# Six middle batches of a fused MoE, attention and FP4 feed-forward kernel: from an engine loop to straight code

**Profiler page.** How to read it: one execution, slowest core, us unless ns; L and a number is a source line. 1 busy time by engine, 2 the same in 40 slices (tenths; PEclk the granted TensorE clock), 3 DMA queues, 4 the chain that set the end, 5 groups by cost and what they waited for, 6 DMA issues and landing times.

```text
span 1810.4 us, 32929 instructions
## 1 busy us (share of the span) xinstructions
PE 1635.8 (90%) x10100; PEld 1183.9 (65%) x10100; DVE 1335.4 (74%) x3809; ACT 809.5 (45%) x2164; POOL 176.1 (10%) x149
## 2 busy tenths in 40 slices
PE   3487899999999999989999999989999999998875
PEld 2275677767776767766776767766776767765553
DVE  3595678777787878867777777867777777877763
ACT  1112445454445444544445444545445444555540
POOL 1001100020001100020001100020011100020000
PEclk9699899999999999999999999999999999999997
DMA  6591000000000000000000000000000000000000
GB/s 178 87 136 38 13 1 4 4 16 4 4 4 17 1 4 5 4 17 4 4 4 17 2 4 5 4 17 5 4 4 17 2 4 5 4 4 5 4 4 6
DMA packets 24459, 30.08 MB, mean 17 GB/s; under 512 B 2815, under 2 KB 19239, under 8 KB 24263
## 3 DMA queue, kind: packets, MB, share of 16 engines
q1 hardware_dynamic: 21632, 23.86, 6.0%
q10 hardware_dynamic: 2054, 2.11, 0.4%
q0 software_dynamic: 576, 1.71, 0.3%
HBM read 18.23 MB, written 9.44 MB: 15 GB/s over the span
## 4 chain that ended last, share of the span: by engine, by line
PE 73%; issue 8%; DVE 7%; POOL 2%; ACT 2%; DVEq 0%; POOLq 0%; DMA 0%; ACTq 0%; SPq 0%
PE ring L1516 10%; PE probs_t L1625 9%; PE ring L1676 9%; PE scores L1615 8%; PE attn_out L1637 8%; PE ring L1527 6%; PE ring L1584 6%; PE ring L1659 5%; PE ring L1692 5%; PE attn_out L1645 3%; PE ring L1593 1%; PE ring L1685 1%; POOL sb_qss L1322 1%; ACT sb_late L1425 1%; POOL sb_x_tok L1308 1%
## 5 line engine op out<-in xcount | busy, mean ns | idle before, releaser
L1421 ACT ACTIVATE sb_late<-sb_late,sb_minus_max 128x512 f32<-128x512 f32 (+3 forms) x512 | 283.8, 556 | 160.8 <-DVE sb_minus_max L1908 159.0
L1908 DVE CUSTOM_DVE_ANT_0 sb_late<-scores,sb_toeplitz,sb_null_s 128x512 f32<-128x512 f32 (+3 forms) x512 | 268.1, 547 | 95.6 <-PE scores L1615 70.8
L1425 ACT ACTIVATE sb_late<-probs_t 128x512 f32<-128x512 f32 (+3 forms) x414 | 183.5, 443 | 246.9 <-PE probs_t L1625 221.3
L1625 PE MATMUL probs_t<-sb_ident,sb_late 128*128 128x128 f32 x1280 | 237.9, 284 | 40.7 <-ACT sb_late L1425 20.2
L1625 PEld LDWEIGHTS probs_t<-sb_ident,sb_late 128*128 128x128 f32 x1280 | 152.3, 141 | 122.7 <-issue 84.0
L1637 PE MATMUL attn_out<-sb_late,sb_values 128*64 128x256 f32 x1280 | 166.9, 390 | 9.2 <-ACT sb_late L1425 7.3
L1527 PE MATMUL ring<-sb_down_w,sb_hidT 128*128 128x256 f32 x640 | 153.7, 383 | 5.1 <-DVE sb_hidT L1799 5.1
L1322 POOL TENSOR_TENSOR sb_qss<-sb_qss,sb_minus_half 128x16 f32<-128x16 f32 x32 | 92.9, 2904 | 404.9 <-DVE sb_qss L1877 404.9
L1527 PEld LDWEIGHTS ring<-sb_down_w,sb_hidT 128*128 128x128 f32 x640 | 118.1, 192 | 21.6 <-DVE sb_hidT L1799 7.0
L1584 PE MATMUL ring<-sb_wq_w,sb_xnT 128*128 128x512 f32 x256 | 126.6, 641 | 0.7 <-DVE sb_q_low L1894 0.7
L1375 ACT ACTIVATE sb_hidT<-ring 128x512 f32<-128x512 f32 x80 | 47.9, 598 | 172.1 <-PE ring L1516 172.1
(11 more groups left out here) (242 smaller groups left out, 3042.1 us busy)
## 6 DMA issues: line engine op xcount, KB each, us to landing
bias_rows<-sb_xnT SPq DMA_DIRECT2D x1, 5120.0 KB, 53.9
sb_x_tok<-in_x_dram SPq DMA_DIRECT2D x8, 512.0 KB, 3.4
sb_toeplitz<-bias_rows SPq DMA_DIRECT2D x16, 256.0 KB, 5.0
out_dram<-sb_late SPq DMA_DIRECT2D x32, 128.0 KB, 1.7
sb_down_w<-in_L_cond_w_down_dram POOLq DMA_DIRECT2D x1, 1024.0 KB, 8.5
sb_wq_w<-in_L_cond_Wq_dram ACTq DMA_DIRECT2D x1, 1024.0 KB
sb_wout_w<-in_L_cond_Wout_dram ACTq DMA_DIRECT2D x8, 128.0 KB
sb_stage<-in_L_cond_w_gate_dram SPq DMA_DIRECT2D x2, 512.0 KB, 11.6
```

Source lines behind the costliest of these rows:

```text
L1421: act.activation(prob[:, n % 3, 0:width], prob[:, n % 3, 0:width], ACT.Exp, scale=-1.0, bias=minus_max[:, n:n + 1], accum_out=row_sum[:, n ...
L1425: copy_probs(act, q, n, lambda out, in_: act.activation(out, in_, ACT.Copy))
L1625: mm = pe.transpose(probs_t[:, j * P:(j + 1) * P], prob[:, n % 3, j * P:(j + 1) * P], ident[:, :])
L1908: dve.tensor_tensor_reduce(prob[:, n % 3, 0:width], scores[n % 2][:, 0:width], toeplitz[:, h, SEQ - width:SEQ], -1.0, null_s[:, t % 2, 1, ...
```

**Old kernel.**

| | us |
|---|---|
| median of three runs | 1815.32 (1814.75 to 1816.78) |
| the profiled execution's own time | 1812.23 |
| its span in the profile | 1810.4 |

**Computes.**

```python
# layer 0: 8 routed experts (top 2) + 2 shared ones, then a linear layer and LoRA, added to x
gp = _leaky(jnp.einsum('th,ehm->etm', x, w_gate))
up = jnp.einsum('th,ehm->etm', x, w_up)
y_all = jnp.einsum('etm,emh->eth', gp * up, w_down)
y = (y_sel * topk_w[..., None]).sum(1).reshape(b, s, h) + p
x = x + (y @ quantised_kernel + bias + (y @ a) @ b)
# layer 1: attention with 16 heads of 64, one shared key and value head, a null key,
# a bias that depends on the distance, causal and padding masks
sim = jnp.einsum('bhid,bjd->bhij', q, k) * SCALE + attn_bias
attn = jax.nn.softmax(jnp.where(mask, sim, neg), axis=-1)
out = ln(jnp.einsum('bhij,bjd->bhid', attn, v) @ Wout, g_out)
# a gated feed-forward layer with blockwise FP4 rounding of inputs and weights, added to x
h = jax.nn.silu(fp4_linear(out, w_gate)) * fp4_linear(out, w_up)
x = x + fp4_linear(h, w_down)
```

**Patch.** The loop over batches 1 to 6 is written out: the builder now plays the middle section six times with Python integers, so each engine gets six copies of its list, all waits are on constants, and addresses that came from the register become constants. The `WANTED` tables of two sections, batch 0 and the middle one, hold other numbers, so the order of the steps in these sections may differ. The steps themselves, their tiles and their buffers stay as they are. In the middle table nearly every number differs.

```diff
     {
-        "D": (32755, 43403, 52243, 76410, 96002, 124181, 140557, 143188, 30326, 83099,),
+        "D": (32755, 41838, 52243, 80318, 96563, 122026, 140557, 143188, 30326, 87007,),
...
     },
     {
-        "D": (152256, 179515, -33924, -13102, 321267, -175899, 281539, -105973, 259541, 234357,),
...
-        "DNr": (38249, 129357, 330929, 100364,),
...
+        "XB": (-479670,),
...
+        "XT": (157082,),
+        "XTr": (111275,),
     },
...
     start, before = 0, [0] * BANKS
     for plan, q, turns in zip(PLANS, (-1, 0, None, NB - 1, NB), (1, 1, NB - 2, 1, 1)):
         if q is None:
-            with eng.Fori(1, NB - 1) as b:
+            for b in range(1, NB - 1):
                 play(Section(plan, b, start, before, b - 1))
         else:
             play(Section(plan, q, start, before))
```

More of the change, by code:

```diff
@@ L260 @@
     {
-        "D": (32755, 43403, 52243, 76410, 96002, 124181, 140557, 143188, 30326, 83099,),
[L262 to L265, removed]
[8 rows of a table removed]
[L274 to L278, removed]
+        "D": (32755, 41838, 52243, 80318, 96563, 122026, 140557, 143188, 30326, 87007,),
+        "DE": (5702, 20659, 21295, 31166, 32094, 58065, 58557, 74784, 83547, 87541, 98099, 123688, 139192, 143568,
+               163070,),
+        "DN": (86994, 136419, 171843,),
+        "DNr": (84058, 136711, 171653,),
[8 rows of a table added]
+        "HTr": (86425, 134343, 160084,),
+        "KEEP": (-6004, -448, 88537, 157444,),
+        "KN": (162422,),
+        "KT": (170148,),
+        "KTr": (172083,),
         "KV": (158874,),
[L280 to L283, removed]
+        "KVr": (164352,),
+        "KX": (166496,),
+        "LN": (151129,),
+        "LN2": (51765, 87651, 149861,),
         "LNX": (154344,),
[6 rows of a table removed]
[6 rows of a table added]
         "MK": (-3155,),
[1 row of a table removed]
[1 row of a table added]
                161221,),
@@ L295 @@
         "NTr": (157694, 157894,),
[L296 to L309, removed]
+        "OE": (37206, 28754, 31144, 42327, 48201, 59577, 74200, 85183, 88587, 98316, 125120, 133108, 144318, 157144,
+               184540,),
+        "PV": (11058, 27066, 29067, 38430, 48678, 57620, 64841, 80456, 86489, 99448, 103106, 130638, 144286, 154244,
+               172319,),
@@ new lines @@
+        "Q": (166154, -1418, 53168, 92212,),
+        "QT": (176399, 177049, 13265, 14314, 61101, 63417, 124270, 100068,),
+        "QTr": (179558, 177699, 14278, 28224, 61801, 73552, 100240, 102635,),
+        "Qc": (164878, -1021, 55274, 90402,),
+        "Qe": (167350, 2199, 56972, 96563,),
+        "Qr": (174315, 8301, 85083, 98347,),
+        "Qs": (168480, 5425, 53845, 96744,),
+        "RB": (12055, 28324, 29350, 38025, 43294, 58576, 48519, 83610, 90936, 99790, 116466, 136619, 150732, 156714,
+               174789,),
@@ L310 @@
+        "RT": (5699,),
         "RTr": (13222,),
         "RW": (19737,),
[18 rows of a table removed]
-        "WNr": (45588, 65407, 136454,),
-        "WO": (46125, 84884, 136554,),
-        "WOr": (58307, 85904, 137416,),
[9 rows of a table removed]
[18 rows of a table added]
+        "WNr": (41563, 65407, 136454,),
+        "WO": (43453, 84884, 136554,),
+        "WOr": (58307, 85904, 137416,),
[9 rows of a table added]
         "XQ": (56344, 93643, 146616,),
-        "XQr": (53834, 95742, 147036,),
+        "XQr": (47856, 96303, 145915,),
         "XT": (2872,),
-        "XTr": (7942,),
+        "XTr": (7579,),
@@ L346 @@
     },
     {
-        "D": (152256, 179515, -33924, -13102, 321267, -175899, 281539, -105973, 259541, 234357,),
-        "DE": (-155270, 42924, -172607, 3803, 112003, 41214, -64786, -37866, 137094, 179041, 271394, -94424, -161694,
-               290403, 137368, 120640,),
-        "DN": (300582, -12415, 7434, -175957,),
-        "DNr": (38249, 129357, 330929, 100364,),
[8 rows of a table removed]
-        "HTr": (-8608, -84306, 162355, -89814,),
-        "KEEP": (13648, -64785, -104290, 48720,),
-        "KN": (456133,),
@@ L364 @@
[L364 to L371, removed]
[10 rows of a table removed]
-        "NTr": (149882, 277449,),
-        "OE": (130694, 123022, 441909, 453116, 208944, -98712, 426176, 164043, 239707, -54197, 242482, 145840, 127886,
-               3072, -175816, -81613,),
-        "PV": (141692, -115991, 254829, -114681, 232829, -90554, 160893, -9161, 177187, 308278, 305684, 308097, 96773,
-               138498, 297105, 333908,),
@@ L387 @@
-        "Q": (-175478, 87452, 345038, 310445,),
-        "QT": (-102565, -8110, 192642, 37507, 45283, 99341, -73570, 430157,),
-        "QTr": (-106459, 128943, 131472, -81938, 157098, 77544, 26933, 307428,),
-        "Qc": (187299, 238720, -67056, -17367,),
-        "Qe": (350577, 122580, 368466, 201511,),
-        "Qr": (127319, 21966, 113985, -113597,),
-        "Qs": (443887, 259991, -59015, -2571,),
-        "RB": (-91154, -228090, 116985, 17925, 16988, 243966, 453778, -4575, 2180, -42041, -87841, 168013, 113677,
-               260523, 119240, -72587,),
@@ L396 @@
-        "RT": (-90421,),
-        "RTr": (5804,),
[21 rows of a table removed]
-        "WNr": (267131, 187985, 460424, -51385,),
-        "WO": (-75160, 136744, 199539, 452925,),
-        "WOr": (-113193, 48177, 177222, -87395,),
[12 rows of a table removed]
-        "XQr": (-55035, -80805, -49225, 373781,),
-        "XT": (-9780,),
-        "XTr": (321454,),
+        "D": (172828, 348094, -352096, 119619, 619188, 88796, 601424, -459955, 84786, 173847,),
+        "DE": (-317291, -217500, -361382, 116802, -378868, 148191, -218899, 68917, 135631, 197331, 10552, 418680,
+               -144413, -355931, -174175, 16557,),
@@ new lines @@
+        "DN": (21630, -50742, 90727, 201652,),
+        "DNr": (78692, 262489, 739700, -53406,),
[8 rows of a table added]
+        "HTr": (-105071, -204464, 98018, 167337,),
+        "KEEP": (259196, -241678, -226091, -429616,),
+        "KN": (580680,),
+        "KT": (46354,),
+        "KTr": (-74973,),
+        "KV": (261113,),
+        "KVr": (-405747,),
+        "KX": (-101156,),
+        "LN": (620763,),
+        "LN2": (67693, 94899, -417980, 180263,),
+        "LNX": (34033,),
[11 rows of a table added]
+        "NTr": (-314960, 488315,),
@@ new lines @@
+        "OE": (218110, 101636, 437406, 687704, 252670, -232283, 319829, -58836, 377708, 15534, -92375, 165460,
+               -169006, -60048, -193636, -170752,),
+        "PV": (264053, 268397, 491356, 288548, 372475, -138835, -15504, 161574, 240952, 512186, 468227, 725803,
+               -18093, 10659, 558374, 364997,),
+        "Q": (-88429, 38765, 365083, 502052,),
+        "QT": (153205, 387189, 417895, -71981, -148110, 80495, 208287, 486993,),
+        "QTr": (-312736, 415240, 249590, 236147, 499924, 377005, -100367, 384712,),
@@ new lines @@
+        "Qc": (152740, -44773, -83457, -285467,),
+        "Qe": (203027, 133638, -64703, 18565,),
+        "Qr": (-231145, 95392, 689189, -218039,),
+        "Qs": (-148636, 512193, 29820, 322366,),
+        "RB": (-211051, -363359, 574872, 28223, 308735, 383183, 109689, 150561, -425114, 83166, -231890, 228977,
+               -19652, 146329, 368091, -192926,),
+        "RT": (-186173,),
+        "RTr": (86134,),
[21 rows of a table added]
+        "WNr": (-525418, 429146, 501071, -255018,),
+        "WO": (35309, -118646, -57427, 418232,),
@@ L437 @@
+        "WOr": (65733, -65368, 665275, -588131,),
[12 rows of a table added]
+        "XQr": (-214205, 205190, -427264, 27615,),
+        "XT": (157082,),
+        "XTr": (111275,),
     },
```

**Predicted.** The prediction took TensorE to bound the middle batches; 15.1 us for the gaps between turns, 3 us for register work and 2 us for the new order made 20 us, from 1815.3 to 1795 us, range 1778 to 1808 us.

**Effect.** New time over old: 0.9847, so faster.

The changed kernel takes 1787.31 us (median of four, 1783.88 to 1788.76) against 1815.03 us before (1811.19 to 1816.78): 0.9847 of the time, 95% interval 0.9826 to 0.9869, or 27.7 us less. The forecast was 1795 us with a range of 1778 to 1808 us. The profiled execution took 1783.88 us, with a span of 1782.1 us.

What follows compares the result with a forecast made beforehand.

Steps and rivals of the forecast that it cites:

- TensorE bounds the middle batches: In a loop turn of 205 us TensorE is busy for 197.1 us, DVE has 158 us of work and ACT 98 us.
- The main cause is the jump back at the end of each turn: Between turns TensorE waits on "issue" with no engine to wait for; straight code removes all five gaps, 15.1 us.
- Constants spare little register work: In the waits of the middle batches, constants save the register work ahead of them: 0.5 us per turn, 3 us in six.
- the comparison: The straight stretch around batch 7 idles 5.9 us of 205, no less than a turn without its gap; registers cost little.
- The new order adds 2 us: In the six middle turns, the new order of steps can add or take tenths of a microsecond each; 2 us gain allowed.
- Straight code isn't starved of instructions: Slower fetching of straight code would show as stalls around batch 7, where TensorE is busy for 199.1 of 205 us.
- The rival: New order fits worse, DVE released later at the heads: 6 us more idle TensorE per turn, 1833 us; slower: 0.06.

**Why the prediction was right, and where its terms were off.**

**TensorE bounds the middle batches: right.** It was busy for 197 of 205 us before and for 195 of 200.7 us after. DVE's work per turn hardly moved (158.6 to 159.3 us), and neither did ACT's.

**The main cause is the jump back at the end of each turn: right, and undersized.** The forecast took 15.1 us for it, five gaps of 3.0 us, all idle time. The loop left as it was, with only a prefetch hint for its closing branch, went from 1818.24 to 1800.05 us, 18.2 us. TensorE's branch fell from 3.59 to 0.43 us in it. ScalarE and VectorE stalled at the same place (2.7 and 2.9 us from their branch to the next entry of their queue, 0.4 us with the hint), so the stall is not TensorE's alone; which engine's matters most is not shown. That code is fetched in the gap is read from the hint's effect and from the instruction packets (six from 779 to 785 us, three with the hint). The size is made up of two parts that the forecast had otherwise. The gap itself was worth less than its length, as some of it is given back in other waits: two turns with the same clock took 204.35 and, with the hint, 201.97 us, 2.4 us for a gap of 3.15, or an estimated 12 us in five. The rest, some 6 us, goes with TensorE's granted clock, which the forecast left out. Behind three of the five gaps it was 0.50 for the next 6 us, and behind one of them eight matmuls took 6.10 us in place of 3.67 us. Over whole executions it was 0.960 to 0.967 before and 0.966 to 0.968 with the hint, and the spans of the kernel before went from 1820.5 us at 0.960 to 1809.4 us at 0.967. The part of 6 us is an estimate from these; no run changed the clock alone.

**Constants spare little register work: wrong in size.** The forecast gave it 0.5 us per turn, 3 us in all. Straight code without any backward branch, but with register values in the waits of five of the six batches, took 1796.68 us; with constants it took 1790.00 us on the same chip, at the same clock. That is 6.7 us, 1.3 us for each of the five batches (in the old order of steps, on two chips, 5.6 us by the ratios 0.9871 and 0.984 to the kernel before). 0.8 to 1.1 us of that is seen in turns of equal clock (199.67 against 198.90 us and 201.59 against 200.47 us), in the first pair all of it as idle time; where the rest lies is not settled. The step that failed was the comparison: a stretch of 205 us around batch 7, taken for straight code, idles for 5.9 us and a turn of the loop without the gap at its end for 4.9 us, so registers were called cheap. But the stretch is 1430 to 1635 us, and TensorE leaves the loop only with its last closing branch, at 1596.5 us. Four fifths of the stretch are the loop's last turn, with register values in its waits (length; busy us of PE, PEld, DVE, ACT, POOL with counts; granted clock; DMA share, GB/s):

```profile
1430.00:1596.50 166.50, 163.63 (x1026) 118.81 (x1026) 132.88 (x364) 82.60 (x214) 14.17 (x11) 1.00 0.01 4
1596.50:1635.00 38.50, 35.50 (x237) 23.19 (x235) 27.17 (x103) 20.33 (x68) 7.16 (x5) 0.96 0.01 4
```

TensorE idles for 2.9 us in the first part and for 3.0 us in the short straight one. So the row compared the loop mostly with itself. Turns with and without registers must hold the same work for such a reading.

**The new order adds 2 us: wrong, it adds nothing here.** The loop written out with the old order took 1789.91 us, ratio 0.984 (0.9821 to 0.9859), and the whole change, run twice, 0.9847 and 0.9841. Inside the loop the new order was worth 0.5% (1808.11 against 1818.24 us). That gain goes with the clock: a median of 58 us of clock time is missing there against 68 us (span times the missing share of the granted clock), 10 us less for 10 us of gain. In the profiled execution of that kernel the clock spells behind the seams are short ones, and the long ones of the kernel before (783 to 789 us at 0.50) are missing. Why another order keeps the clock higher is not shown.

**Straight code isn't starved of instructions: right, though the row given for it was mostly the loop's last turn.** The changed kernel keeps TensorE busy for 97% of a turn, and the page after has no "issue" wait left ahead of the transposes, where there were five of 3.0 us.

**The sum.** Forecast 15.1 + 3 + 2 = 20 us. Measured in steps from kernel to kernel, in part across two chips: 18 us for the hint on the branch, 3 us more for having no backward branch and one batch off the registers, 7 us for constants in the other five, 0 us for the order: 28 us, and the change measured 27.7 us. Two terms were too small by 3 to 6 us and 4 us, and one was too large by 2 us. The gain was thus 8 us larger than forecast, and the time of 1787.3 us is in the range because the range was wide. Part of the gain, some 10 us by the clock time missing (55 to 58 us in straight code against 68 us), comes by way of the clock, for which the sum had no term. The rival (a worse order, 1833 us) did not come: no kernel with the new order was slower than its partner with the old one by more than the intervals allow.

**What to carry to other kernels.**

A gap on "issue" at a loop's end, on the engine that bounds the kernel, was worth most of its length per turn here (2.4 of some 3 us), and more where the clock fell with it (a turn of 205.23 us in place of 204.35): look at the granted clock and at the time of the first matmuls behind the gap, and compare whole turns, as a spell of low clock can stand elsewhere in the other kernel (here 0.51 some 20 us behind the seam). A branch that looks short in a queue can still have its stall behind it (0.05 us on ScalarE, and 2.7 us to the next entry): look at the next entry of the same queue. Before writing a loop out, try a prefetch hint on its closing branch; here it brought 18 of 28 us for one instruction per turn and engine. Tune the order of the steps after the code's form is settled: an order that was worth 0.5% in the loop was worth nothing in straight code. And before a stretch is called straight code, look for the time of the loop's last branch.

**What the runs showed of the hardware that was not expected.**

The same taken branch stalled three queues for about 3 us and two hardly at all. On TensorE the stall stood within the branch (3.4 to 3.7 us, and 4.7 us in the median of the kernel with another order in the loop). On ScalarE and VectorE the branch took 0.05 and 0.07 us, and the next entry of the queue came 2.7 and 2.9 us later. On SyncE and GpSimd, whose lists are short (some 40 and 50 instructions in a turn), it came within 0.2 us. With the hint TensorE's branch took 0.43 us, and ScalarE's and VectorE's next entries came after 0.4 us. TensorE's branch took 0.07 us in the median of the kernel where it was never taken (straight code with registers).

TensorE's granted clock stood at half for the 6 us behind a stall of 3 us (0.50 from 783 to 789 us), though TensorE was busy for 96% of the turn (197.27 of 205.23 us). It did so behind three of five such stalls. In stretches of 1 us from 780 to 795 us it was 1.00 until 782 us, 0.70 in the next, 0.50 from 783 to 789 us, 0.89 in the next, and 1.00 from 790 us. What sets it off is not shown. Executions of one and the same kernel differed in their mean granted clock (0.960 to 0.967), and their spans by 11 us with it.
